# Mixture-of-experts and graph kernel on one core: two, three and three graphs in the first three groups, and 40 sums kept back instead of 84

## The chip, the cores and the metric

The kernel runs on one core of a Trainium2 chip. The metric is the device time of one execution in microseconds (us). Three runs of the kernel before took 10403.23, 10409.04 and 10428.39 us; their median is 10409.04 us. A change of 0.3% is 31 us.

## The reference, cut to what matters

The input is 64 graphs of 128 tokens with 128 features, and a 0/1 adjacency matrix for each graph. Eight layers add to `x` one after the other, each on a layer-normed `x`; no value ever passes from one graph to another:

```
x = x + L0_gnn(ln(x), adj)   # 17-tap convolution, distance attention, GRU
x = x + L0_ffn(ln(x))        # 8 experts, top 2
x = x + L1_gnn(ln(x), adj)   # attention over the graph, gate
x = x + L1_ffn(ln(x))        # 6 experts of 3 layers, top 2
x = x + L2_gnn(ln(x), adj)   # masked softmax attention
x = x + L2_ffn(ln(x))        # product-key memory, below
x = x + L3_gnn(ln(x), adj)   # sum over neighbours, 2 layers
x = x + L3_ffn(ln(x))        # 8 experts of width 512, top 2
```

`L2_ffn` is the layer that the change is about. For each token and each of 8 heads it scores 2 x 128 half keys, takes the best 16 of each half, adds them in pairs, and takes the best 16 pairs. Each pair names a row of a table with 131,072 rows of 256 numbers (key and value), so a token needs 128 rows. The rows of a head are summed with softmax weights, and a causal attention over the 128 tokens of the graph follows.

## The kernel before, in words

A graph is called a **tile** where its memory layer is meant; there are 64. A **group** is one or more graphs whose layers run together: `SIZES` (L17) gives the group sizes, 15 groups of four graphs, then one of three and one of one. Matrix and vector instructions outside the memory layer take all graphs of a group at once, so a group of four has operands of 512 columns (128 for each graph) and some steps are repeated once for each graph.

The memory layer of a tile has four parts.

- **Search** (`search_dve`, from L1110 on): two turns for each graph, each with five rows of vector work on eight score rows (L1117, L1120, L1124, L1128, L1131).
- **Lookup** (`lookup_dve`, L346 to L401): the best pairs and their row numbers. L401 writes `idx_cur`, and from then on the rows of this tile can be fetched.
- **Gathers and sums**: GpSimd (POOL) issues 125 indirect DMAs for each tile (L1204), 8000 in all; each brings one row for each of the 128 tokens into a slot of `ring`, which has `RING` = 18 slots. The last 3 of the 128 row sets of a tile are fetched by SyncE (SP) with 384 DMAs of 1 KB (L1234, `rows_sync`) into `sync_rows`. VectorE (DVE) adds each row set with its weight: 128 **sums** for each tile (`sum_dve`, L1255, L1257, L1262), in one fixed order. Gather g waits until the sum that used its slot 18 gathers earlier is done.
- **Attention** (`attend_*`) of a tile, once its 128 sums are done; it ends in L1355.

The work of the engines is one program order that the host writes out. `pass_of(p)` puts together a pass: the first six layers of group p (`cur`), the attentions of the tiles of group p-1 (`mid`), and the last two layers of group p-2 (`old`). Where the lookups of a group stand depends on its place and size:

- In group 0, and in a group of under four graphs, `at_once` makes the first two lookups follow their own graph inside the search.
- In any other group the first two lookups stand at the end of the pass (`early`), after the search of all four graphs and the routing of the last layer, mixed with the experts of `old`.
- The third and fourth graph (`late`) are looked up in the next pass, inside `l0ffn` and `l1ffn`. With no late tile, the expert loops of these two layers hold no sums.

Sums are placed on DVE by `fill(n)`: it adds n x `PACE` (0.84) to a count `due`, and issues sums up to it. Three limits hold `due` back:

```
return min(looked[0] * PER_TILE, (attended[0] + 2) * PER_TILE + 2 * (TOPK - 1))
...
soon = started[0] * PER_TILE - (RESERVE if started[0] < B else 0)
due[0] = max(min(due[0] + n * PACE, bound(), soon), done[0])
```

`looked` counts lookups that are finished, `attended` attentions, `started` lookups that have begun; `PER_TILE` is 128. So with `RESERVE` (L35) at 84, no more than 128 k - 84 sums stand ahead of lookup k (counted from 0). Below, **sum n** is the n-th sum of the program.

SP has one more order: in `rows_sync`, the last 32 of the 384 DMAs of tile t stand behind a wait for the lookup of tile t+1 (`places_sync`). The sums 126 to 128 of a tile wait for all 384.

Of the kernel before, what the change touches and what calls it, by code (L numbers as in the profile page):

```python
# [13 lines left out]
B = 64  # L14
GRAPHS = 4
T = GRAPHS * P
SIZES = [GRAPHS] * 15 + [3, 1]  # L17
TAPS = 17
PAD = TAPS // 2
HEADS = 8  # L20
# [11 lines left out]
NEG = 9.0e15  # L32
LOW = -3.0e38
PACE = 0.84
RESERVE = 84  # L35
EPS = 1e-5


# [57 lines left out]
def build(nc, x_d, adj_d, table_d, wbig_d, cols_d, rows_d, b2_d, out_d):  # L96
# [3 lines left out]
    with ExitStack() as ctx:  # L100
# [184 lines left out]

        groups = [Group(n, sum(SIZES[:n]), size) for n, size in enumerate(SIZES)]

# [1210 lines left out]
        with nc.Block() as block:  # L1498
# [63 lines left out]
            def _(dve):  # L1562
# [4 lines left out]
                def bound():  # L1567

                    return min(looked[0] * PER_TILE, (attended[0] + 2) * PER_TILE + 2 * (TOPK - 1))
# [7 lines left out]
                def fill(n):  # L1577

                    soon = started[0] * PER_TILE - (RESERVE if started[0] < B else 0)
                    due[0] = max(min(due[0] + n * PACE, bound(), soon), done[0])  # L1580
# [121 lines left out]
```

## Time and profile before

| | us |
|---|---|
| median of three runs | 10409.04 |
| the profiled execution | 10406.52 |
| its span on the core | 10404.7 |
| DVE busy | 7652.4 (74%) |
| POOL busy | 7611.0 (73%) |
| PE busy | 5049.6 (49%) |
| ACT busy | 2401.8 (23%) |

The span runs from the first to the last instruction of the core; the execution's own time is 1.8 us longer. The row of POOL counts only the instructions' own time: time in which POOL prepares the next DMA is not in it. The page's 40 slices of equal length are even for POOL and DMA from the second one on; the first is lower on both.

### The profile page before, as it was taken

The numbers are of one execution on the slowest core, as the hardware profiler recorded it, in microseconds if no ns is written. First come the engines' busy times: TensorE is split into PE (matmuls) and PEld (weight loads), VectorE is DVE, ScalarE is ACT, GpSimd is POOL, SyncE is SP. The second block draws the span as 40 slices with busy tenths as digits, with TensorE's granted clock in tenths as the row PEclk, the third lists the DMA queues.
The fourth block names the chain that finished last, engine by engine and source line by source line (L and its number), as shares of the span: only waits on it lengthen the run. The fifth ranks groups of instructions, "written<-read, shape, count | busy, mean of one in ns | idle before, by whom it ended". The sixth has DMA issues, their size and how long they took to land. (4 is left out here: it accounts for less than half of the span.)

```text
span 10404.7 us, 146591 instructions
## 1 busy us (share of the span) xinstructions
PE 5049.6 (49%) x22416; PEld 3598.0 (35%) x22416; DVE 7652.4 (74%) x28523; ACT 2401.8 (23%) x4508; POOL 7611.0 (73%) x8013
## 2 busy tenths in 40 slices
PE   5343445364554635545364453645445364442426
PEld 3232333243333423333243333433333243331325
DVE  3877687777878777786776877777786776867565
ACT  2121222122222212222122222222222122221213
POOL 0776777777777777777777777777777777777775
PEclk7666667676666757666576665767667676665657
DMA  1333333333333333333333333333333333333333
GB/s 53 108 109 92 109 110 108 109 110 109 110 109 108 110 109 110 109 108 110 109 110 109 110 108 109 110 109 109 109 108 109 109 110 109 109 108 108 109 108 86
DMA packets 487737, 1108.75 MB, mean 107 GB/s; under 512 B 181097, under 2 KB 230385, under 8 KB 486386
## 3 DMA queue, kind: packets, MB, share of 16 engines
q0 software_dynamic: 384000, 1049.09, 34.8%
q1 hardware_dynamic: 79634, 38.82, 1.4%
q10 hardware_dynamic: 23136, 11.47, 0.4%
q14 instruction: 790, 6.47, 0.2%
q8 instruction: 177, 2.90, 0.1%
HBM read 1094.46 MB, written 4.19 MB: 106 GB/s over the span
## 5 line engine op out<-in xcount | busy, mean ns | idle before, releaser
L1204 POOL DMA_INDIRECT ring<-in_table_dram,idx_cur x8000 | 7609.0, 951 | 2735.9 <-issue 1850.6
L1257 DVE SCALAR_TENSOR_TENSOR ps<-ring,wgt_cur,ps 128x256 f32<-128x256 f32 x7104 | 3182.1, 485 | 1738.5 <-DMA ring<-in_table_dram,idx_cur 1688.3
L321 PE MATMUL ps<-wbig,tmps 128*128 128x128 f32 (+1 forms) x8832 | 1290.6, 328 | 1210.0 <-ACT tmps L1093 954.0
L321 PEld LDWEIGHTS ps<-wbig,tmps 128*128 128x128 f32 (+1 forms) x8832 | 1221.5, 238 | 1661.8 <-ACT tmps L1093 987.2
L484 PE MATMUL ps<-ident,xn 128*128 128x128 f32 x512 | 144.8, 435 | 1569.1 <-DVE xn L465 1569.1
L321 PE MATMUL ps<-xq,wbig 128*128 128x128 f32 x2048 | 470.3, 412 | 834.1 <-DVE place L1131 567.1
L321 PEld LDWEIGHTS ps<-xq,wbig 128*128 128x128 f32 x2048 | 419.9, 309 | 882.6 <-DVE place L1131 571.5
L321 PE MATMUL ps<-xnT,wbig 128*128 128x512 f32 (+5 forms) x1054 | 695.5, 759 | 45.9 <-ACT xnT L478 33.1
L659 ACT ACTIVATE tmps<-ps,cols 128x512 f32<-128x512 f32 (+2 forms) x646 | 427.7, 662 | 1079.8 <-PE ps L321 1078.8
L484 PEld LDWEIGHTS ps<-ident,xn 128*128 128x128 f32 x512 | 91.4, 216 | 1599.6 <-DVE xn L465 1595.5
L670 DVE SCALAR_TENSOR_TENSOR x<-ps,sml,x 128x128 f32<-128x128 f32 x1408 | 397.4, 344 | 143.7 <-PE ps L321 130.6
L1102 ACT COPY simb<-ps 128x512 f32<-128x512 f32 x256 | 137.4, 589 | 1210.0 <-DVE place L1131 1035.1
L321 PE MATMUL ps<-tmps 128*128 128x128 f32 x1280 | 242.4, 352 | 238.9 <-DVE tmps L971 178.0
L321 PE MATMUL ps<-at_q,wbig 128*128 128x512 f32 (+2 forms) x544 | 311.1, 665 | 65.7 <-DVE at_q L681 65.7
L321 PE MATMUL ps<-at_k,wbig 128*128 128x512 f32 (+2 forms) x544 | 294.5, 625 | 91.9 <-DVE at_k L681 91.7
L391 DVE TENSOR_TENSOR simb<-ps,tmps 128x1600 f32<-128x1600 f32 (+1 forms) x192 | 327.9, 1708 | 2.3
L394 DVE TENSOR_REDUCE tmps<-simb 128x32 f32<-128x1600 f32 (+1 forms) x192 | 326.5, 1701 | 0.1
L321 PE MATMUL ps<-tmps,wbig 128*128 128x512 f32 (+2 forms) x510 | 310.8, 723 | 15.7 <-DVE tmps L1169 15.4
L321 PEld LDWEIGHTS ps<-tmps 128*128 128x128 f32 x1280 | 214.4, 255 | 296.5 <-DVE tmps L971 182.7
L1255 DVE TENSOR_SCALAR ps<-ring,wgt_cur 128x256 f32<-128x256 f32 x512 | 237.9, 482 | 96.7 <-DMA ring<-in_table_dram,idx_cur 93.0
L473 ACT ACTIVATE std<-bn_mv,eps_col 128x4 f32<-128x4 f32 (+2 forms) x136 | 40.4, 297 | 1123.3 <-DVE bn_mv L459 1123.3
L321 PE MATMUL ps<-h1pad,wbig 128*128 128x512 f32 (+2 forms) x578 | 276.7, 643 | 0.0
(244 smaller groups left out, 9038.5 us busy)
## 6 DMA issues: line engine op xcount, KB each, us to landing
sync_rows<-in_table_dram SPq DMA_DIRECT2D x24576, 1.0 KB
ring<-in_table_dram,idx_cur POOLq DMA_INDIRECT x8000
wbig<-in_wbig_dram SPq DMA_DIRECT2D x1, 10027.0 KB, 29.1
out_dram<-x ACTq DMA_DIRECT2D x15, 256.0 KB, 3.0
adj_row<-in_adj_dram ACTq DMA_DIRECT2D x14, 256.0 KB
b_all<-place_cur SPq DMA_DIRECT2D x192, 0.5 KB
x<-in_x_dram ACTq DMA_DIRECT2D x12, 256.0 KB, 3.0
wbig<-in_wbig_dram SPq DMA_DIRECT2D x1, 1793.5 KB
```

What stands on the lines that cost most here:

```text
L321: return nc.tensor.matmul(out, lhsT, rhs, start=start, stop=stop, skip_group_check=True)
L391: ch.link(nc.vector.tensor_tensor(look, code[:, hs, 0:n].unsqueeze(2).to_broadcast(shape), posf[:, hs, ks].unsqueeze(3).to_broadcast(shape ...
L394: ch.link(nc.vector.tensor_reduce(fidx[:, hs, ks], look, AXX, ALU.min, apply_absolute_value=True))
L473: nc.scalar.activation(std, bn_mv[:, :, 1], ACT.Sqrt, bias=eps_col[:, 0:1]).then_inc(A.sem, 1)
L484: ins = nc.tensor.transpose(tok(ps[0], g), tok(xn, g), ident)
L659: nc.scalar.activation(hidden[n % 3], ps[n % 2], ACT.Gelu, bias=C(bias, n)).then_inc(A.sem, 1)
L670: ins = nc.vector.scalar_tensor_tensor(tok(x, g), tok(ps[2 + e % 2], g), sml[4][:, g, e:e + 1], tok(x, g), ALU.mult, ALU.add)
L1102: ins = nc.scalar.copy(simb[:, n % 2, 4 * hh:4 * hh + 4, :], banks[2 + hh].rearrange("p (u k) -> p u k", u=4))
L1204: pool.indirect_dma_start(ring[:, g % RING, :], None, table_d, bass.IndirectOffsetOnAxis(lookup_slot(idx_cur, t)[:, c:c + 1], 0))\
L1255: nc.vector.tensor_scalar(acc, row, w, None, ALU.mult).then_inc(sums_done, 1)
L1257: nc.vector.scalar_tensor_tensor(acc, row, w, acc, ALU.mult, ALU.add)\
```

## The change

Two numbers. The group sizes become two, three, three, thirteen times four, three, one: 18 groups in place of 17. `RESERVE` becomes 40.

```diff
-SIZES = [GRAPHS] * 15 + [3, 1]
+SIZES = [2, 3, 3] + [GRAPHS] * 13 + [3, 1]
...
-RESERVE = 84
+RESERVE = 40
```

Group 0 now holds tiles 0 and 1, group 1 tiles 2 to 4, group 2 tiles 5 to 7, group 3 (the first of four graphs) tiles 8 to 11. The order of the gathers, of the sums among themselves and of the last two groups stays. What moves is where sums and lookups stand on DVE. Three places follow, all on DVE.

**The start of the search of the group that holds tile 8** (`ring` and `sync_rows` are the fetched rows, `kv` and `ps` the sums, `simb` the scores). Before, from the attention's last row on:

```order
L1355 TENSOR_TENSOR x<-x,ps 128x128
L456 BN_STATS bn_st<-x 128x6 x4
L459 BN_AGGR bn_mv<-bn_st 128x2 x4
L1257 SCALAR_TENSOR_TENSOR ps<-ring,wgt_cur,ps 128x256 x3
L1262 SCALAR_TENSOR_TENSOR kv<-ring,wgt_cur,ps 128x256
L463 RECIPROCAL rstd<-std 128x4
L465 TENSOR_SCALAR xn<-x,bn_mv,rstd 128x128 x4
L1262 SCALAR_TENSOR_TENSOR kv<-ring,wgt_cur,ps 128x256
L1255 TENSOR_SCALAR ps<-ring,wgt_cur 128x256 x2
L1257 SCALAR_TENSOR_TENSOR ps<-ring,wgt_cur,ps 128x256 x4
L1117 MAX score<-simb 128x8 x8
L1120 MATCH_REPLACE tmps<-score,simb 128x128 x8
```

The same place in the changed kernel:

```order
L1257 SCALAR_TENSOR_TENSOR ps<-ring,wgt_cur,ps 128x256 x8
L1355 TENSOR_TENSOR x<-x,ps 128x128
L456 BN_STATS bn_st<-x 128x6 x4
L459 BN_AGGR bn_mv<-bn_st 128x2 x4
L463 RECIPROCAL rstd<-std 128x4
L465 TENSOR_SCALAR xn<-x,bn_mv,rstd 128x128 x4
L1117 MAX score<-simb 128x8 x8
L1120 MATCH_REPLACE tmps<-score,simb 128x128 x8
L1124 MAX score<-tmps 128x8 x8
L1128 MAX_INDEX place<-score,simb 128x8 x8
L1131 MAX_INDEX place<-score,tmps 128x8 x8
```

The sums between these rows are gone. The eight last sums shown end with sum 984, which is 8 x 128 - 40; the next sum stands after eight turns of the search, the routing of the last layer and the first 18 rows of lookup 8.

**The search of group 1, ahead of lookup 2.** Before, lookup 2 stood inside `l0ffn` of the next pass, right behind sums and a short routing:

```order
L1262 SCALAR_TENSOR_TENSOR kv<-ring,wgt_cur,ps 128x256 x2
L1255 TENSOR_SCALAR ps<-ring,wgt_cur 128x256 x2
L1257 SCALAR_TENSOR_TENSOR ps<-ring,wgt_cur,ps 128x256 x3
L723 COPY sml<-ps 128x32
L687 MAX sml<-sml 128x8 x4
L690 MAX_INDEX idx<-sml 128x8 x4
L692 CAST sml<-idx 128x32
L694 TENSOR_TENSOR sml<-sml,iota 128x32
L695 TENSOR_TENSOR sml<-sml,iota 128x32
L725 TENSOR_TENSOR sml<-sml 128x32
L346 TENSOR_TENSOR tmps<-score 128x8x16
```

Now it stands behind the first graph's two turns in the search of its own group:

```order
L1257 SCALAR_TENSOR_TENSOR ps<-ring,wgt_cur,ps 128x256 x6
L1060 SCALAR_TENSOR_TENSOR x<-ps,x 128x384
L456 BN_STATS bn_st<-x 128x6 x3
L459 BN_AGGR bn_mv<-bn_st 128x2 x3
L463 RECIPROCAL rstd<-std 128x3
L465 TENSOR_SCALAR xn<-x,bn_mv,rstd 128x128 x3
L1117 MAX score<-simb 128x8 x8
L1120 MATCH_REPLACE tmps<-score,simb 128x128 x8
L1124 MAX score<-tmps 128x8 x8
L1128 MAX_INDEX place<-score,simb 128x8 x8
L1131 MAX_INDEX place<-score,tmps 128x8 x8
```

A second turn of five such rows follows, then the lookup. The six sums in the first row end with sum 216 (2 x 128 - 40), and no sum stands from there to the first 18 rows of lookup 2.

**Lookup 9, right behind lookup 8.** Before, its first sums took rows of `ring`:

```order
L346 TENSOR_TENSOR ps<-place 128x8x8
L1257 SCALAR_TENSOR_TENSOR ps<-ring,wgt_cur,ps 128x256 x4
L361 TENSOR_TENSOR ps<-ps,cols 128x400
L364 MAX tmps<-tmps 128x8 x8
L367 MATCH_REPLACE simb<-tmps 128x50 x8
```

Now two of them take the rows that SP fetches:

```order
L346 TENSOR_TENSOR ps<-place 128x8x8
L1257 SCALAR_TENSOR_TENSOR ps<-ring,wgt_cur,ps 128x256 x2
L1257 SCALAR_TENSOR_TENSOR ps<-sync_rows,wgt_cur,ps 128x256
L1262 SCALAR_TENSOR_TENSOR kv<-sync_rows,wgt_cur,ps 128x256
L361 TENSOR_TENSOR ps<-ps,cols 128x400
L364 MAX tmps<-tmps 128x8 x8
```

One more sum stands in lookup 9, and the next ones only in the following pass. In the groups of four after that, the order repeats as before with about 20 fewer sums held back: the numbers of tiles 12, 16, 20 and so on are written 30 sums ahead of the end of the tile before, where it was 49.

## Rows read from the trace of the kernel before

**Rows 1.** The page, part 5: the gathers and the sums

```profile
L1204 POOL DMA_INDIRECT ring<-in_table_dram,idx_cur x8000 | 7609.0, 951 | 2735.9 <-issue 1850.6
L1257 DVE SCALAR_TENSOR_TENSOR ps<-ring,wgt_cur,ps 128x256 f32<-128x256 f32 x7104 | 3182.1, 485 | 1738.5 <-DMA ring<-in_table_dram,idx_cur 1688.3
```

**Rows 2.** Line L1204: ns min/median/max, first and last start in us

```profile
L1204 POOL DMA_INDIRECT ring<-in_table_dram,idx_cur x8000: 942/946/1761, 259.9 to 10346.7; - x196
```

**Rows 3.** Timeline of POOL: start us, length us, what, idle time before

```profile
268.77 0.94 POOL L1204 DMA_INDIRECT ring<-in_table_dram,idx_cur  x1 [0.30 <-issue]
270.02 0.95 POOL L1204 DMA_INDIRECT ring<-in_table_dram,idx_cur  x1 [0.30 <-issue]
...
847.12 0.94 POOL L1204 DMA_INDIRECT ring<-in_table_dram,idx_cur  x1 [39.24 <-DVE ps L1257]
```

**Rows 4.** Busy us in stretches: PE, PEld, DVE, ACT, POOL, clock, DMA

```profile
80.80:111.80 31.00, 29.78 (x160) 20.95 (x160) 9.68 (x34) 12.28 (x17) 0.00 (x0) 0.95 0.00 1
158.50:180.20 21.70, 19.54 (x72) 10.88 (x72) 7.43 (x26) 9.53 (x13) 0.00 (x0) 0.84 0.00 0
13.80:218.90 205.10, 143.63 (x522) 85.20 (x523) 56.95 (x217) 61.28 (x99) 0.00 (x0) 0.75 0.14 55
10385.70:10403.00 17.30, 16.28 (x110) 13.32 (x108) 4.29 (x14) 10.00 (x28) 0.00 (x0) 1.00 0.00 1
```

**Rows 5.** Groups by form, DVE and ACT: one operation at two widths

```profile
L586 DVE TENSOR_TENSOR tmps<-tmps 128x512 f32<-128x512 f32 x15 | 10.4, 692 | 0.5
L586 DVE TENSOR_TENSOR tmps<-tmps 128x384 f32<-128x384 f32 x1 | 0.6, 566 | 0.0
...
L659 ACT ACTIVATE tmps<-ps,cols 128x512 f32<-128x512 f32 x570 | 391.7, 687 | 992.6 <-PE ps L321 992.6
L659 ACT ACTIVATE tmps<-ps,cols 128x384 f32<-128x384 f32 x38 | 22.0, 580 | 50.4 <-PE ps L321 50.4
```

**Rows 6.** Stretch before the fifth lookup, line L1257 alone (instructions in brackets)

```profile
789.90:843.30 53.40, 0.00 (x0) 0.58 0.15 42
```

**Rows 7.** Timeline of DVE there: search, attention, the fifth lookup

```profile
805.26 1.65 DVE L1117 MAX8 score<-simb 128x8 f32<-128x128 f32 x8
815.02 1.63 DVE L1117 MAX8 score<-simb 128x8 f32<-128x128 f32 x8
...
824.57 0.29 DVE L1131 FIND_INDEX8 place<-score,tmps 128x8 uint32<-128x128 f32 x1
843.04 0.29 DVE L1355 TENSOR_TENSOR x<-x,ps 128x128 f32<-128x128 f32 x1 [6.72 <-PE ps L321]
844.16 0.99 DVE L346 TENSOR_TENSOR tmps<-score 128x128 f32<-128x128 f32 x7
846.36 1.66 DVE L1257 SCALAR_TENSOR_TENSOR ps<-ring,wgt_cur,ps 128x256 f32<-128x256 f32 x4
...
876.73 0.28 DVE L401 TENSOR_TENSOR idx_cur<-tmps,head_base 128x128 uint32<-128x128 f32 x1
```

**Rows 8.** Timeline of DVE: head of a search; a routing of one graph

```profile
208.00 0.88 DVE L456 BATCH_NORM_STATS2 bn_st<-x 128x6 f32<-128x128 f32 x4
218.87 0.29 DVE L1117 MAX8 score<-simb 128x8 f32<-128x128 f32 x1 [7.89 <-ACT simb L1102]
...
10371.92 0.29 DVE L456 BATCH_NORM_STATS2 bn_st<-x 128x6 f32<-128x128 f32 x1
10380.35 0.34 DVE L681 TENSOR_SCALAR at_q<-tmps,cols 128x128 f32<-128x128 f32 x1 [0.52 <-ACT tmps L863]
```

**Rows 9.** Timeline of SP around the lookup of tile 8 (numbers at 1500.1)

```profile
1499.92 2.64 SPq L1216 DMA_DIRECT2D b_all<-place_cur  x3
1505.01 54.98 SPq L1234 DMA_DIRECT2D sync_rows<-in_table_dram  x142
```

**Rows 10.** Timelines: the numbers of tile 16 written, and their first gather

```profile
2758.31 0.28 DVE L401 TENSOR_TENSOR idx_cur<-tmps,head_base 128x128 uint32<-128x128 f32 x1
...
2810.93 0.95 POOL L1204 DMA_INDIRECT ring<-in_table_dram,idx_cur  x1 [0.30 <-issue]
```

## The prediction

> **What bounds the kernel now.** I read the page's costliest groups first, then the one line of the gathers, then POOL's timeline. POOL issues 8000 gathers at 0.951 us of busy time, and DVE's largest idle item is waiting for them: 1688.3 us [rows 1]. From the first gather at 259.9 to the last at 10346.7 are 10,087 us [rows 2], and two neighbours start 1.25 us apart [rows 3]: 7999 x 1.25 = 9,999 us. So POOL runs nearly without a break. The rest, 88 us, is one pause of 39.2 us, which a sum on DVE ends at 847.12 [rows 3], and 49 us of short waits all over. The time is therefore: start of the first gather, plus 8000 x 1.25, plus pauses, plus a tail of 58 us from the last gather to the end of the span (10404.7 less 10346.7). The gathers' number and order stay, and so does the order of the last two groups; I take tail and short waits as they are. What the change can move is the start and the pauses.
>
> **The start.** Group 0's layers run from 13.8 to 218.9, in 205.1 us, of which PE is busy 143.6, DVE 57.0 and ACT 61.3 [rows 4]: 262 us of work in 205, so a busy microsecond counts 0.78 on the way. With two graphs for four, PE's columns halve: 72 us less. DVE falls less: 692 ns at 512 columns and 566 at 384 go on to about 440 at 256, and with the small rows that don't shrink I take 30% of 57, 17 us. ACT's 687 and 580 ns give about 473 [rows 5], and its table loads stay: 20% of 61, 12 us. Together 101 x 0.78 = 79 us. I take off 5 for PE's clock, which was 0.95 in the expert loop and averages 0.75 over the stretch [rows 4]. The search and lookup of the first graph, 41 us, stay. **Gain 74 us**: first gather at 186. Upper bound 102 (all halves). Lower bound: PE at the 1.2 GHz level all through, clock 0.50; then its half work takes 143.6 x 0.5 x 0.75 / 0.5 = 108, the saving is (36 + 29) x 0.78 = 51.
>
> A rule speaks against smaller groups here. The row: in the tail, one graph's experts keep PE busy 16.3 of 17.3 us, with the granted clock at 1.00, the 2.4 GHz level [rows 4]. The Trainium skill, "TensorE: Matmul & The Clock Gate", section "HAM oscillation — how this bites in real kernels", says that thin work with gaps sends PE back to half rate again and again, and advises to pad it. By that rule the gain at the start would be the 51 us of the lower bound; the row of the tail speaks for the full clock in the expert loops, though not in the thin stretches between them.
>
> **The old pause** goes. In the 53.4 us before lookup 4 no L1257 runs [rows 6]: 428 sums stood done, which is 4 x 128 - 84. POOL filled its 18 slots and stopped. In the new order no sum limit stands there: **gain 39 us** (40.2 between two starts, less 1.25).
>
> **New pauses.** The same mechanism prices them: POOL has 18 slots, some 16 of them ahead when DVE keeps up, so it runs on for 16 x 1.25 = 20 us after DVE's last sum; each further microsecond without a sum is lost. Prices: a turn of the search 9.76 us (815.02 less 805.26), an attention 18.5 us (824.86 to 843.33), start of a lookup to its first sum 2.2 us (844.16 to 846.36), a whole lookup with 31 sums 32.8 us, 0.4 us a sum [rows 7]; the head of a search 10.9 us; the routing of one graph 8.4 us [rows 8], which for three I take as 13 (between 8.4 and three times that, nearer the small end, since most of its rows are not repeated for each graph).
>
> - *Tile 8.* Sum 984 is followed by the head of the search, eight turns, the routing and the lookup's first rows: 10.9 + 78.1 + 13 + 0.8 (the two conversions of the search's places) + 2.2 = 105 us. Less 20: **85**. POOL then has 1000 - 981 = 19 gathers, 24 us. The lookup takes 32.8 us and I add 7 for four expert steps and four more sums: 40, of which 38 stand behind the first sum: 38 - 24 = **14** idle. Behind lookup 8 the sums of tile 7 need SP's last rows. SP starts the copy of the places at 1499.92, goes on at 1505.01, and then issues 142 DMAs in 55 us [rows 9], 0.387 each: 5.1 + 32 x 0.387 = 17.5, with some 2 for the landing 19.5 us. Lookup 9 asks for them about 4 us after lookup 8, so DVE stands 15 us; the rest of lookup 9, its experts and the next layer norm take some 28. The first sum of tile 8 comes 47 us after its numbers; the ring covers 22.5: **25**. Together 124 (bounds: 85 + 5 + 8 = 98, and 90 + 20 + 35 = 145).
> - *Tile 2.* Sum 216, head (10), two turns 19.5, lookup start 2.9 with its conversions: 32 us. Both expert loops of group 1 hold no sums; the second takes 21.7 us for four graphs [rows 4] and the first 31.0, so about 16 and 23 for three. They cost some 8 us and leave DVE 6 us late, so the cover is 14: pause 18 to 20. Then 19 gathers (24 us) against 30 us of lookup behind the first sum: 6. Together **34** (bounds 15 and 45).
> - *Third graph of group 2.* `bound` stops the sums at 670 = (3 + 2) x 128 + 30 until the attention of tile 3 is done: two turns 19.5, an attention 18.5, conversions and layer norm 3, less 18 to 20: **23** (18 to 30). The same limit at 798, with one attention behind it: **6** (0 to 12).
> - *Expert loops of `l1ffn` without sums*, 21.7 us for group 3, with DVE already 8 to 10 us late there: **20** (0 to 28); for group 2: **3** (0 to 8).
>
> Sum 124 + 34 + 23 + 6 + 20 + 3 = **210 us**.
>
> **What costs nothing.** In the groups of four that follow, numbers are written later against the gathers. Tile 16's stand ready at 2758.6, its first gather is at 2810.9: 52 us of lead [rows 10]. 19 sums fewer are 24 us: 28 us of lead are left, and POOL's idle time is the only thing that counts. If that cover were gone, each of the 13 groups would pay what is missing.
>
> **The sum.** The profiled execution took 10406.5 us, 2.5 under the median of 10409.0. 10406.5 - 74 - 39 + 210 = 10503.5, so about **10504 us**, 0.9% slower. Against the median I leave it there; 2.5 us are nothing beside the bounds.
>
> **The rivals.**
>
> 1. *The pauses overlap with DVE's own lateness and stay at their lower ends, and the start gives most of its 102 us.* 98 + 15 + 18 = 131 for tiles 8, 2 and the third graph, nothing for the loops; 10406.5 - 39 - 97 + 131 = 10401. For it: one pause gives DVE time to catch up, so the next starts from full cover. Against it: the largest term is ten rows of DVE in a line with durations that the trace shows. Within 0.3%: chance 0.07.
> 2. *Faster: the pause at tile 8 isn't there, since DVE's search of four graphs finds POOL far behind.* The place is sum 984. If POOL's gathers of tile 7 came so late that they were still being issued during the eight turns, only the head gain and tile 2's loss would be left: 10406.5 - 113 + 34 + 23 = 10350. It decides where POOL is more than 85 us behind DVE at sum 984. Against it: sum 984 itself needs its gather, so POOL cannot be behind it; for it only that an order on paper isn't a trace. Chance 0.04, and 0.01 for other ways to a gain.
> 3. *The lead of the later groups is gone.* If lookups 12, 16 and so on run 10 us later than POOL needs them, that is 13 x 10 = 130 us more: 10634. For it: the lead shrinks by nearly half. Against it: the order repeats from pass to pass, so one lead of 28 us stands for all. Chance 0.04.
> 4. *All pauses at their upper ends* (145 + 45 + 30 + 12 + 28 + 8 = 268) *and the start at 51:* 10406.5 - 39 - 51 + 268 = 10585. Chance 0.10 for the region above 10550.
>
> That the change doesn't do what it says is excluded: the order shows the new group widths and the missing sums.
>
> **How the numbers follow.** The forecast keeps 0.74. With rivals 3 and 4 slower is 0.88, same 0.07, faster 0.05, where 0.3% or 31 us is about what a measurement of this kernel can tell from no change. The range leaves out the top of rival 4, rival 3 and most of 1 and 2: 10435 to 10565.
>
> **What would show it.** Right: first gather near 186 (175 to 210); no pause near 430 gathers; one of about 85 us at gather 981, followed by one that L401 ends after gather 1000 and one of about 25 us 18 gathers later; one that L401 ends after gather 250; from tile 12 on, 1.25 us a gather as before. Wrong: pauses over 2 us in later groups, a wait for L401 at tiles 12, 16 and so on, or a first gather after 220.

## The result

The changed kernel took 10496.24 us (median of 4 runs, 10491.69 to 10499.2) against 10406.48 for the kernel before on the same chip: ratio 1.0085, 95% interval [1.0072, 1.0098]. It is slower by 0.9%, 8 us under the forecast of 10504. The rows below are from one profiled execution of each kernel: 10406.52 us before and 10491.69 after, the shortest of the four.

| us | before | after |
|---|---|---|
| span | 10404.7 | 10489.9 |
| first gather | 259.9 | 182.2 |
| last gather | 10346.7 | 10432.1 |
| pauses (gaps between two gather starts over 2.2 us, less 1.25 each), with their number | 38.9 (1) | 210.5 (11) |
| short waits (all other gaps, less 1.25 each) | 49.1 | 40.7 |
| tail | 58.0 | 57.8 |

The account closes: -77.7 at the start, +171.6 in pauses, -8.4 in short waits, -0.2 in the tail make 85.3, and the spans differ by 85.2.

### The profile page after: what moved, and what is told of

Same layout as the page of the kernel before. It is cut to its first block and busy times, and to the rows that moved or that the text cites. A ratio compares the mean times of both kernels' runs of the same rounds, so it can differ in the third digit from the quotient of the medians.

```text
span 10489.9 us, 147352 instructions
## 1 busy us (share of the span) xinstructions
PE 5067.1 (48%) x22624; PEld 3636.3 (35%) x22624; DVE 7669.5 (73%) x28617; ACT 2447.8 (23%) x4636; POOL 7600.8 (72%) x8013
## 5 line engine op out<-in xcount | busy, mean ns | idle before, releaser
L1204 POOL DMA_INDIRECT ring<-in_table_dram,idx_cur x8000 | 7598.9, 950 | 2831.4 <-issue 1847.5
L1257 DVE SCALAR_TENSOR_TENSOR ps<-ring,wgt_cur,ps 128x256 f32<-128x256 f32 x7104 | 3175.7, 484 | 1693.5 <-DMA ring<-in_table_dram,idx_cur 1646.2
L321 PE MATMUL ps<-xnT,wbig 128*128 128x512 f32 (+7 forms) x1116 | 704.8, 730 | 47.1 <-ACT xnT L478 33.9
L659 ACT ACTIVATE tmps<-ps,cols 128x512 f32<-128x512 f32 (+3 forms) x684 | 437.5, 640 | 1190.0 <-PE ps L321 1188.9
L321 PE MATMUL ps<-at_k,wbig 128*128 128x512 f32 (+3 forms) x576 | 307.7, 619 | 159.4 <-DVE at_k L681 159.3
L321 PE MATMUL ps<-at_q,wbig 128*128 128x512 f32 (+3 forms) x576 | 319.2, 648 | 87.4 <-DVE at_q L681 87.4
L321 PE MATMUL ps<-tmps,wbig 128*128 128x512 f32 (+3 forms) x540 | 310.0, 687 | 17.4 <-DVE tmps L1169 16.5
L321 PEld LDWEIGHTS ps<-xnT,wbig 128*128 128x128 f32 (+2 forms) x1116 | 224.4, 242 | 187.0 <-issue 81.2
L473 ACT ACTIVATE std<-bn_mv,eps_col 128x4 f32<-128x4 f32 (+3 forms) x144 | 42.7, 297 | 1041.7 <-DVE bn_mv L459 1041.7
```

What stands on the lines that cost most here:

```text
L321: return nc.tensor.matmul(out, lhsT, rhs, start=start, stop=stop, skip_group_check=True)
L473: nc.scalar.activation(std, bn_mv[:, :, 1], ACT.Sqrt, bias=eps_col[:, 0:1]).then_inc(A.sem, 1)
L659: nc.scalar.activation(hidden[n % 3], ps[n % 2], ACT.Gelu, bias=C(bias, n)).then_inc(A.sem, 1)
L1204: pool.indirect_dma_start(ring[:, g % RING, :], None, table_d, bass.IndirectOffsetOnAxis(lookup_slot(idx_cur, t)[:, c:c + 1], 0))\
L1257: nc.vector.scalar_tensor_tensor(acc, row, w, acc, ALU.mult, ALU.add)\
```

## The profile after

The page's two costliest groups answer to [rows 1]: neither has more work. DVE waits 42 us less for gathers, and POOL idles more.

```profile
L1204 POOL DMA_INDIRECT ring<-in_table_dram,idx_cur x8000 | 7598.9, 950 | 2831.4 <-issue 1847.5
L1257 DVE SCALAR_TENSOR_TENSOR ps<-ring,wgt_cur,ps 128x256 f32<-128x256 f32 x7104 | 3175.7, 484 | 1693.5 <-DMA ring<-in_table_dram,idx_cur 1646.2
```

The gathers' line, as in [rows 2]:

```profile
L1204 POOL DMA_INDIRECT ring<-in_table_dram,idx_cur x8000: 940/946/1481, 182.2 to 10432.1; - x196
```

What POOL waited for in the changed kernel (us in total, times, longest). Before the first gather it waits 179.5 for L401; nearly all the rest of that row are the waits after gathers 250 and 1000.

```profile
POOL ring L1204 <- issue: 1847.5, 6059, 0.3
POOL ring L1204 <- DVE ps L1257: 643.0, 1673, 86.9
POOL ring L1204 <- DVE idx_cur L401: 198.1, 4, 179.5
POOL ring L1204 <- DVE ps L1255: 92.3, 178, 23.4
POOL ring L1204 <- DVE kv L1262: 50.5, 86, 21.9
```

POOL's timeline at the eleven pauses. Each row is the gather that ends one; the idle time in brackets holds the 0.30 us that every gather has, so the pause is the bracket less 0.30. The pause in the third row of [rows 3] is not among them.

```profile
364.11 0.94 POOL L1204 DMA_INDIRECT ring<-in_table_dram,idx_cur  x1 [11.80 <-DVE ps L1257]
...
447.89 0.94 POOL L1204 DMA_INDIRECT ring<-in_table_dram,idx_cur  x1 [5.67 <-DVE ps L1257]
...
503.77 0.94 POOL L1204 DMA_INDIRECT ring<-in_table_dram,idx_cur  x1 [14.83 <-DVE ps L1257]
...
533.88 0.94 POOL L1204 DMA_INDIRECT ring<-in_table_dram,idx_cur  x1 [5.99 <-DVE idx_cur L401]
...
884.41 0.94 POOL L1204 DMA_INDIRECT ring<-in_table_dram,idx_cur  x1 [14.47 <-DVE ps L1255]
...
1100.26 0.94 POOL L1204 DMA_INDIRECT ring<-in_table_dram,idx_cur  x1 [21.95 <-DVE kv L1262]
...
1408.05 0.94 POOL L1204 DMA_INDIRECT ring<-in_table_dram,idx_cur  x1 [13.56 <-DVE ps L1257]
...
1590.21 0.94 POOL L1204 DMA_INDIRECT ring<-in_table_dram,idx_cur  x1 [86.94 <-DVE ps L1257]
...
1627.33 1.03 POOL L1204 DMA_INDIRECT ring<-in_table_dram,idx_cur  x1 [12.27 <-DVE idx_cur L401]
...
1673.07 0.94 POOL L1204 DMA_INDIRECT ring<-in_table_dram,idx_cur  x1 [23.43 <-DVE ps L1255]
```

The eleventh, after gather 798, is 2.6 us. All lie before gather 1019 of 8000. From tile 9 on no gap between two starts reaches 1.8 us, and the numbers of tiles 12, 16, 20 and 24 are ready 29.8 to 30.4 us before their first gather.

What the engines did while POOL idled, in the longest pause and in the one after gather 673 (columns as in [rows 4]):

```profile
1503.27:1590.21 86.94, 25.64 (x145) 20.71 (x143) 79.99 (x522) 15.56 (x27) 0.01 (x1) 0.54 0.01 2
1078.31:1100.26 21.95, 14.57 (x80) 13.61 (x80) 7.66 (x26) 9.38 (x26) 0.01 (x1) 0.72 0.03 10
```

In the first, DVE was busy 80 of 87 us: that pause is DVE's own work, the search above all. In the second it was busy 7.7 of 22 us and waited 13 us for PE in the attention.

DVE and SP around lookup 9, the place of the last pause:

```profile
1626.78 0.28 DVE L401 TENSOR_TENSOR idx_cur<-tmps,head_base 128x128 uint32<-128x128 f32 x1
...
1642.76 0.49 DVE L1257 SCALAR_TENSOR_TENSOR ps<-sync_rows,wgt_cur,ps 128x256 f32<-128x256 f32 x1 [12.64 <-DMA sync_rows<-in_table_dram]
...
1671.14 0.87 DVE L456 BATCH_NORM_STATS2 bn_st<-x 128x6 f32<-128x128 f32 x4 [3.21 <-DMA x<-in_x_dram]
1672.34 0.84 DVE L1255 TENSOR_SCALAR ps<-ring,wgt_cur 128x256 f32<-128x256 f32 x2
```

```profile
1626.89 1.93 SPq L1216 DMA_DIRECT2D b_all<-place_cur  x3
1631.27 48.48 SPq L1234 DMA_DIRECT2D sync_rows<-in_table_dram  x128
```

SP starts to copy the places while L401 of lookup 8 still runs (1626.89 against 1626.78 to 1627.06). Only then does it issue the last rows of tile 7, and DVE stands 12.64 us for them, as the forecast had it in kind (15).

The start: stretches of the changed kernel's group 0 (columns as in [rows 4]). The last is all of it up to the first search row; the first two are `l0ffn`'s and `l1ffn`'s expert loops.

```profile
51.20:71.80 20.60, 19.36 (x102) 16.28 (x102) 5.30 (x17) 10.50 (x19) 0.00 (x0) 0.80 0.00 1
100.30:115.00 14.70, 12.77 (x54) 9.04 (x54) 4.00 (x13) 7.24 (x14) 0.00 (x0) 0.76 0.00 0
13.84:141.00 127.16, 84.97 (x342) 61.45 (x343) 34.47 (x136) 46.75 (x91) 0.00 (x0) 0.71 0.20 84
```

The layers take 127 us where they took 205. Against [rows 4] the first loop has gone from 31.0 to 20.6 us and its granted clock from 0.95 to 0.80, the second from 21.7 to 14.7 and from 0.84 to 0.76. Each loop begins at the 1.2 GHz level, 0.50, and rises once to 2.4 GHz, 1.00. For the first loop, the kernel before and then the changed one:

```profile
80.80:83.70 2.90, 2.90 (x4) 1.22 (x5) 0.65 (x1) 0.69 (x1) 0.00 (x0) 0.50 0.00 0
83.70:111.80 28.10, 26.88 (x157) 19.73 (x156) 9.03 (x33) 11.59 (x16) 0.00 (x0) 1.00 0.00 1
```

```profile
51.20:59.60 8.40, 7.95 (x27) 6.25 (x28) 1.03 (x3) 3.54 (x6) 0.00 (x0) 0.50 0.00 0
59.60:71.80 12.20, 11.41 (x77) 10.02 (x76) 4.27 (x14) 6.96 (x13) 0.00 (x0) 1.00 0.01 1
```

## The experiments

**One half of the change at a time.** The kernel before with 40 sums kept back:

```diff
-RESERVE = 84
+RESERVE = 40
```

> Group sizes of before, 40 sums kept back. Theory (a pause of POOL is the stretch that DVE spends without a sum, less some 20 us that the ring covers): the limit before lookup 4 moves from sum 428 to 472, so the 39 us pause shrinks to about 2; but then POOL has 19 gathers left against the lookup, 7 us idle, and lookup 5 behind it stands for SP's last rows of tile 3, about 25 us. 34 us for 39: 10401 us, within 0.3% of before. Rival (the smaller reserve is what makes the change slow): 50 us or more slower than before. Other rival (the reserve gives its 39 us whole): 10367 us.

Measured 10380.63 us, ratio 0.9974 [0.9964, 0.9985]: faster than both kernels, and 20 us under the expected 10401. The first gather is at 261.0. Two pauses with 18.0 us together stand for the 38.9 of before, and the short waits fall from 49.1 to 42.1. Expected were 2 us at the limit, 7 for the lookup and 25 behind it, 34 in all; measured are 0, 5.7 and 12.3. The last one was priced at twice its size. POOL's timeline shows the two:

```profile
894.95 1.03 POOL L1204 DMA_INDIRECT ring<-in_table_dram,idx_cur  x1 [6.00 <-DVE idx_cur L401]
...
929.82 0.94 POOL L1204 DMA_INDIRECT ring<-in_table_dram,idx_cur  x1 [12.60 <-DVE ps L1255]
```

The new sizes with 84:

```diff
-SIZES = [GRAPHS] * 15 + [3, 1]
+SIZES = [2, 3, 3] + [GRAPHS] * 13 + [3, 1]
```

> Group sizes of the change, 84 sums kept back. Theory: sum limits at 172 and 940. The pause ahead of lookup 2 grows from some 15 to about 70 us, but the waits for L401 at tiles 2 and 8 (6 and 12 us) and the 23 us behind lookup 8 go, since POOL keeps 63 gathers in hand; the pause ahead of lookup 8 grows from 87 to about 123, the one at gather 673 shrinks. In all some 20 us over the changed kernel: 10516 us, 1.0% over before. Rival (the reserve makes the change slow): back to about 10410 less the gain at the start, 10330.

Measured 10516.31, ratio 1.0102 [1.0085, 1.0119], as expected. The sizes alone make the kernel slower. 40 in place of 84 is a gain with the sizes of before and with the new ones: 27 us in the first case, against 10407.62 for the kernel before on the same chip, and 20 us in the second, a difference of medians from two chips on which the kernel before differed by 1 us. With 84 the two limits that matter cost 68.2 and 125.3 us (gathers 187 and 937); POOL's timeline at the second:

```profile
1588.04 0.95 POOL L1204 DMA_INDIRECT ring<-in_table_dram,idx_cur  x1 [125.64 <-DVE ps L1257]
```

With 40 there are 44 more gathers before each limit, yet the same places (231 with 250, and 981 with 1000 and 1018) cost 20.2 and 121.7: the first got back 48 us, the second 3.6. Of the 52 together, 35 are lost again on the way: the changed kernel has 41.2 us of pauses at gathers 198, 518 and 673, where the run with 84 has 5.9 at 477.

**The order on SP.** The changed kernel, where the places of tiles 2 and 8 are copied behind all 384 loads of the tile before:

```diff
-                    if j == BY_SYNC - 1 and p0 == P - LOADS and t < B - 1:
+                    if j == BY_SYNC - 1 and p0 == P - LOADS and t < B - 1 and t not in (1, 7):
                         places_sync(sp, t + 1)
...
+            if t in (1, 7):
+                places_sync(sp, t + 1)
```

> The changed kernel; after tiles 1 and 7 SP issues all 384 row loads before it waits for the next lookup. Theory: DVE's wait of 12.6 us for sync_rows in lookup 9 goes, and the pause of POOL 18 gathers into tile 8 falls from 23 to about 10.5 us; every other pause stays. 10483 us, 13 us under the changed kernel. Rival (that pause is the search and experts behind lookup 8, the wait for SP is hidden): the pause stays at 23 and the time at 10496.

Measured 10476.15, ratio 1.0066 [1.0049, 1.0083], 20 us under the changed kernel and 7 under the expected 10483. The last pause falls from 23.1 to 10.4 us, as meant. That every other pause would stay was wrong: the one at gather 518 falls by 6.6 us (14.2 to 7.5), two tiles behind the first edit. In the changed kernel DVE waits for SP's rows in three tiles one after the other, the last of them there:

```profile
549.38 0.49 DVE L1257 SCALAR_TENSOR_TENSOR ps<-sync_rows,wgt_cur,ps 128x256 f32<-128x256 f32 x1 [6.80 <-DMA sync_rows<-in_table_dram]
...
702.70 0.49 DVE L1257 SCALAR_TENSOR_TENSOR ps<-sync_rows,wgt_cur,ps 128x256 f32<-128x256 f32 x1 [10.01 <-DMA sync_rows<-in_table_dram]
...
856.88 0.49 DVE L1257 SCALAR_TENSOR_TENSOR ps<-sync_rows,wgt_cur,ps 128x256 f32<-128x256 f32 x1 [7.07 <-DMA sync_rows<-in_table_dram]
```

In the run the longest such wait is 0.7 us. SP's own queue says why, changed kernel first (start, length, count), then the run:

```profile
537.66 149.15 SPq L1234 DMA_DIRECT2D sync_rows<-in_table_dram  x384
686.86 1.77 SPq L1216 DMA_DIRECT2D b_all<-place_cur  x3
691.07 149.38 SPq L1234 DMA_DIRECT2D sync_rows<-in_table_dram  x384
840.50 1.77 SPq L1216 DMA_DIRECT2D b_all<-place_cur  x3
```

```profile
538.73 137.04 SPq L1234 DMA_DIRECT2D sync_rows<-in_table_dram  x352
675.83 1.77 SPq L1216 DMA_DIRECT2D b_all<-place_cur  x3
680.04 148.99 SPq L1234 DMA_DIRECT2D sync_rows<-in_table_dram  x384
829.08 1.78 SPq L1216 DMA_DIRECT2D b_all<-place_cur  x3
```

From one copy to the next are 153.6 us for 384 loads, and POOL takes 125 x 1.25 = 156.3 for its share of a tile. SP has under 3 us to spare per tile, so what lookup 2's wait holds up at 533 still stands at 857. In the run 32 loads fewer stand behind that wait, and SP is 11 us earlier from there on.

**The four-graph search of group 3.** It looks up its first two tiles inside its search:

```diff
-            return range(min(2, gr.size)) if gr.number == 0 or gr.size < GRAPHS else range(0)
+            return range(min(2, gr.size)) if gr.number in (0, 3) or gr.size < GRAPHS else range(0)
```

> The changed kernel; group 3, the first of four graphs, also looks up its first two tiles inside its search. Theory (what is missing is gathers in hand, so a pause taken away at one group comes back at the next): the 87, 12 and 23 us at tile 8 go; a pause of about 42 us at the limit of 1054 sums comes, and ahead of lookup 12 one of about 23, an idle time of 12 and one of 23: 103 for 122, 10477 us. Rival (the pause at tile 8 stands on its own): all 122 us gained, 10374 us, which would beat both kernels.

Measured 10501.07, ratio 1.009 [1.0073, 1.0107]: no gain, and neither of the two times expected (10477 and 10374). The pauses come back in the next group, as the theory had it, but larger: 54, 30, 12 and 24 us for 42, 23, 12 and 23. Pauses in POOL's timeline of the run:

```profile
1637.78 0.94 POOL L1204 DMA_INDIRECT ring<-in_table_dram,idx_cur  x1 [54.64 <-DVE kv L1262]
...
2215.81 0.94 POOL L1204 DMA_INDIRECT ring<-in_table_dram,idx_cur  x1 [30.47 <-DVE ps L1257]
```

The 86.6 us at gather 981 became 54.3 at 1048 and, in the next group, 30.2 at 1481, followed by 12.2 at 1500 and 24.4 at 1518. With 3.4 at 1173 that is 124.5 us for 121.7 in the changed kernel: the pauses moved, and their sum stayed.

**Sums in the expert loops that hold none.**

```diff
                     for e in range(8):
-                        expert_dve(dve, F0, e, 8, 2, x)
+                        fill(3); expert_dve(dve, F0, e, 8, 2, x)
...
                     for e in range(6):
-                        expert_dve(dve, F1, e, 6, 1, x)
+                        fill(3); expert_dve(dve, F1, e, 6, 1, x)
```

> The changed kernel; the expert loops of l0ffn and l1ffn without a late lookup ask for 3 x 0.84 sums before each expert. Theory (sums only move; the limits at 216, 670 and 984 stay): the pauses in expert loops, at gathers 136, 198, 518 and 905, go (11.5, 5.4, 14.2 and 13.3 us, 44 in all), but each limit is reached earlier, ahead of l2gnn (group 1), inside lookup 6 and at the last attention of group 2, and the pauses there grow by about 30, 12 and 15 us: 10510 us, as slow as the changed kernel or a little slower. Rival (each pause stands on its own): 44 us gained, 10452 us.

Measured 10519.37, ratio 1.0109 [1.0092, 1.0125]: 23 us slower than the changed kernel. The loops' own pauses go: 11.5, 5.4 and 13.3 to nothing, 14.2 to 4.0. The next limits take more than that:

```profile
513.70 0.94 POOL L1204 DMA_INDIRECT ring<-in_table_dram,idx_cur  x1 [44.56 <-DVE ps L1257]
...
1117.14 0.94 POOL L1204 DMA_INDIRECT ring<-in_table_dram,idx_cur  x1 [39.33 <-DVE kv L1262]
...
1609.32 0.94 POOL L1204 DMA_INDIRECT ring<-in_table_dram,idx_cur  x1 [99.25 <-DVE ps L1257]
```

44.3 for 14.5, 39.0 for 21.7 and 98.9 for 86.6: 59 us more, for 40 saved. The gathers that end these three pauses start 9.9, 16.9 and 19.1 us later than in the changed kernel, so sums put into a pass made the pass longer, and POOL meets the same sum limit either way.

**Twelve slots in place of 18.** The changed kernel:

```diff
-RING = 18
+RING = 12
```

> The changed kernel with 12 slots of the ring for 18. Theory (the ring covers its slots times 1.25 us of DVE without sums): each pause that a sum ends grows by 6 x 1.25 = 7.5 us (the one at gather 981, now at 975, to about 94), the two waits for L401 shrink by as much (12 to 4.5, 6 to 0); 47 us net, and small new pauses in the groups of four where DVE goes 13 to 20 us without a sum: 10543 us or somewhat more. Rival (the pauses are set by the search and the lookups alone, not by the ring): the same pauses, 10496 us.

Measured 10592.96, ratio 1.018 [1.0163, 1.0197], 50 us over the expected 10543. The forecast had priced a pause as the stretch without a sum less the slots. The pauses stand exactly six gathers earlier (130, 192, 225, 512, 667, 792, 899, 975, 1012), and the four largest of the changed kernel are 7.6, 7.6, 7.8 and 6.4 us longer (gathers 975, 1012, 667 and 225), for 6 x 1.25 = 7.5; the other five, all under 15 us in the changed kernel, grow by 3.7 to 8.7. The waits for L401 after gathers 250 and 1000 got shorter: 5.7 to under 1, and 12.0 to 4.5. In all the pauses grow by 56 us up to gather 1500, for 47 expected, and by 37 in later groups, where 18 slots cover every stretch and 12 do not; the theory had named those pauses and given them no size.

**Sixty sums kept back,** the kernel before:

```diff
-RESERVE = 84
+RESERVE = 60
```

> Group sizes of before, 60 sums kept back, between the two. Theory: the limit ahead of lookup 4 is sum 452, two turns of the search later, so the pause falls from 39 to about 18 us; POOL keeps 39 gathers in hand against the lookup, so no wait for L401 and no wait of DVE for SP's rows: about 10388 us, 0.2% under before. Rival (any smaller reserve brings the SP wait): no gain, 10400 or more.

Measured 10379.67, ratio 0.9975 [0.9965, 0.9984], 8 us under the expected 10388; the short waits are 40.2 us for 49.1, which the theory had not reckoned with. There is one pause of 18.9 us, at gather 461, and the numbers of tile 4 are ready 19.7 us ahead of their first gather. With 40 POOL waits 5.7 us for them, and the pauses come to 18.0. The two runs differ by 1 us.

**The wait for SP in the better order.** With 40 alone, DVE stands 7.28 us for `sync_rows` in lookup 5. The kernel before with `RESERVE` 40 and the places of tile 4 last:

```diff
-RESERVE = 84
+RESERVE = 40
...
-                    if j == BY_SYNC - 1 and p0 == P - LOADS and t < B - 1:
+                    if j == BY_SYNC - 1 and p0 == P - LOADS and t < B - 1 and t != 3:
...
+            if t == 3:
+                places_sync(sp, t + 1)
```

> The kernel before with 40 sums kept back, and SP copies the places of tile 4 behind all 384 loads of tile 3 (not ahead of the last 32). Theory (in the run with 40 alone, the wait of 7.28 us for sync_rows at 910.67 is SP's order, and it is what makes most of the 12.3 us pause at gather 518): that wait is gone, the pause at gather 518 falls to about 5 us, and the time is 10374 us, 7 less than with 40 alone. Rival (SP is late at tile 3 for want of time, not by its order, so the wait stays or returns one tile later, since SP has under 3 us to spare per tile): 10381.

Measured 10374.18, ratio 0.9968 [0.9956, 0.998]. The wait is gone, the pause at gather 518 falls from 12.3 to 4.9, and nothing comes back a tile later. It has the lowest median of all the kernels.

**The same with 50 kept back.** Beside the last kernel:

```diff
-RESERVE = 40
+RESERVE = 50
```

> As the run with 40 and the places of tile 4 last, with 50 sums kept back. Theory: the sum limit stops POOL 10 gathers (12.5 us) later than with 60, so its pause of 18.9 us becomes 6.4; the numbers of tile 4 stand ready some 4 us ahead, so no wait for L401; the wait for SP's rows is gone: sum of pauses 6 to 10 us in place of 18, and 10371 us. Rival (the pauses follow DVE's total work up to that lookup, and a moved limit only moves the pause to another place): 10380.

Measured 10376.0, ratio 0.997 [0.9959, 0.9981]: between the theories. The pause at the limit is 8.3 us, for 6.4 expected, and two small ones of 2.1 and 1.2 stand behind it: 11.6 for 9.6 with 40. The two are not told apart. Sixty with this order on SP was not run; in the run with 60, DVE does not wait for `sync_rows` at tile 3 as it does with 40, so there is no such wait to remove.

**Four groups of three.** The changed kernel:

```diff
-SIZES = [2, 3, 3] + [GRAPHS] * 13 + [3, 1]
+SIZES = [3] * 4 + [GRAPHS] * 12 + [3, 1]
```

> The changed kernel with group sizes 3, 3, 3, 3, then twelve times 4, 3, 1. Theory (a small group costs each time, since its pass holds two attentions or three and a whole search in less gather time, and the step from three to four costs what it cost at tile 8): the first gather is near 221 (half way between 182 and 260), groups 1 to 3 each show the pauses of group 2 (14 + 22 + 3 + 13 us), and the step up to four graphs at tile 12 shows 87, 12 and 23 us: about 10406 - 39 - 39 + 8 less short waits + 150 + 122 = 10590, more or less 40. Rival (the pauses are a debt of the small first group alone, and equal groups of three run without): only the step at tile 12 remains, 10445.

Measured 10525.94, ratio 1.0114 [1.0099, 1.013]: 64 us under the theory and 81 over the rival, so neither size is right, but the theory's step is. The first gather is at 218.4. Up to gather 1298 the pauses sum to 68 us (16, 8 and 44 in the passes of groups 1, 2 and 3), and then comes the step from three graphs to four:

```profile
2244.31 0.94 POOL L1204 DMA_INDIRECT ring<-in_table_dram,idx_cur  x1 [87.01 <-DVE ps L1257]
```

The gaps at gathers 1405, 1481, 1500 and 1518 are 13.92, 87.96, 13.22 and 24.47 us; in the changed kernel those at 905, 981, 1000 and 1018, 500 earlier, are 14.51, 87.88, 13.22 and 24.38. The step costs 135 us in both places, behind 2, 3, 3 and behind four groups of three. Groups of three among themselves cost 68 in three passes, less than half of the 150 that came of taking group 2's pauses three times over, and not the same in each.

## Why the prediction was right, and where it was not

- **The start**: 77.7 us for 74. PE's busy time fell by 59 us (72 forecast), DVE's by 22 (17), ACT's by 15 (12): 96 x 0.78 = 75. The step that PE's work halves was wrong. The trace has 342 matrix instructions on PE for 522, and at the clock of before its 85.0 us would be 85.0 x 0.71 / 0.75 = 80, an estimate, where half is 72; some 5 us more are the clock, for which the forecast had put 5 aside. Too much taken off for PE and too little for DVE and ACT nearly cancel. The tail's row had been taken to speak for the full clock in the expert loops. That holds for most of each loop, not for its start: `l0ffn`'s loop ran at 0.50 for 8.4 us where it was 2.9 before, with PE busy 7.95 us of the 8.4. Ahead of each of the two loops the clock was 0.50 in either kernel, with PE busy 43 to 50% of the time (67.4 to 80.8 and 140.0 to 158.5 before, 46.0 to 51.2 and 75.0 to 100.3 after). The Trainium skill, "TensorE: Matmul & The Clock Gate", section "HAM oscillation — how this bites in real kernels", says that thin work with gaps drops PE to half rate again and again. The trace agrees over the layers as a whole, with a mean of 0.75 before and 0.71 after, but not inside the two loops, where the clock rose once and stayed. The gain of 51 us, reckoned from the 1.2 GHz level throughout, did not come.
- **The old pause**: gone, as forecast.
- **Tile 8**: 86.6, 12.0 and 23.1 for 85, 14 and 25; 121.7 for 124. In the last, DVE stood 12.6 us for SP where 15 were reckoned, and the rest of lookup 9 with the layer norm behind it took 29.6 us (1642.76 to 1672.34) for 28; the layer norm's wait of 3.2 us for `x` in it I had not named.
- **Tile 2**: 5.7 behind the limit for 6; at it 14.5 for 18 to 20. The loops ahead of it cost 11.5 and 5.4, 17 us for 8. The whole is 37 for 34. The two may belong together: a pause in the loops would give back the lead that the forecast had taken off at the limit. No run tried it apart; the run with sums in the loops is in line with it, with 17 us less there and 30 us more at the limit.
- **Third graph of group 2**: 21.6 for 23. **Limit at 798**: 2.6 for 6.
- **Loops of `l1ffn`**: group 3's 13.3 for 20; group 2's 14.2 for 3. The second had the wrong mechanism: I had looked for expert steps alone. The run with the other order on SP showed that some 7 us of it are DVE's wait for SP's rows, since SP was still late from tile 2. The 7.5 us left are still over the 3.
- **Short waits**: taken as they are, they fell by 8.4 us. They are 49.1 and 48.9 in the two traces with 84, and 40.2 to 46.5 in those with 40 to 60 and 18 slots. That fewer sums kept back shortens them is what these single executions suggest; it was not tried apart.
- **Later groups**: a lead of 30 us for 28, and no cost.

The pauses summed to 210.5 for 210. For the sum limits the mechanism was right: DVE's stretch without a sum, less the slots. That the sum agrees to a microsecond is luck, since terms that were 11 too small and 7 too large cancel, among others. The profiled execution came 12 us under the 10503.5 reckoned for it, by 3.7 at the start and 8.4 in the short waits. Rival 2 fell since POOL was not behind at sum 984, and rival 3 since the lead held. Rival 1's pauses did not stay at their lower ends, 210.5 for 131; what it argues for, that one pause shortens the next, may be seen at tile 2 alone.

What the prediction did not say is why no order tried with these sizes comes near the kernel before. The runs with the lookups inside the search and with sums in the expert loops each removed a pause and met it again at the next limit; only the order on SP gave something, 20 us. That is consistent with one reading: a pass cannot be shorter than its own chain of layers, search and sums, while POOL has only the gathers of the group before, two or three tiles for a pass that now serves three or four. The step from three to four costs 135 us, and an order that begins with four has no such step. Of that chain, the 87 us at tile 8 are DVE's work and most of the 22 at gather 673 its wait for PE; for a whole pass the two were not parted by a run.

## What to carry to other kernels

Making the first group smaller starts the engine that bounds the kernel earlier, but each following group must be computed in the time that the smaller one keeps that engine busy; price the step up before the head start (here 78 us gained, 172 lost in pauses). A pause priced as "stretch without a release, less slots times period" held within 2 us for the three longest here (86.6 for 85, 23.1 for 25, 21.6 for 23) and missed by 7 to 11 in the expert loops; removing one is a gain only if the next limit is also far, so the sum over all limits is what to look at. Before trusting a queue that is idle by its busy share, compare its period with that of the bound engine: a queue with under 3 us to spare per tile carries a delay for tiles.

## What the hardware showed

SP's queue is nearly a second bound. It issues 384 loads of 1 KB in 149.4 us, 0.389 each, and with the copy of the places needs 153.6 us a tile where POOL needs 156.3; no busy share on the page shows this. The mean granted clock of one expert loop was 0.95 with four graphs and 0.80 with two, though PE was busy 96% and 94% of it. The loss stands at its head: after a stretch at 0.50 the clock stayed there for 2.9 and 8.4 us of the loop, with PE busy 2.90 and 7.95 us of them, and was 1.00 for the rest.
